# Layer 1 of a two-layer gated cross-attention kernel: the router works on raw rows with centred weights, and the side work of the steps is ordered anew

**Trace summary.** How to read it: one execution, slowest core, us unless ns; L and a number is a source line. 1 busy time by engine, 2 the same in 40 slices (tenths; PEclk the granted TensorE clock), 3 DMA queues, 4 the chain that set the end, 5 groups by cost and what they waited for, 6 DMA issues and landing times.

```text
span 1089.3 us, 15737 instructions
## 1 busy us (share of the span) xinstructions
PE 1029.1 (94%) x5835; PEld 857.7 (79%) x5835; DVE 605.1 (56%) x1069; ACT 515.9 (47%) x1187; POOL 418.2 (38%) x334
## 2 busy tenths in 40 slices
PE   7999999999999999999999999989999888897498
PEld 5888878888888888888888888867878666675486
DVE  6722345555555555555555556855657578986543
ACT  4322355555555555555555545643132477776232
POOL 1400333333333333333333323644305377675254
PEclk9999999999999999999999999999999979998599
DMA  8836622222222222222222222421001111112220
GB/s 289 245 106 196 196 92 88 88 87 86 81 87 84 82 83 84 86 87 88 88 87 88 87 88 78 127 68 59 1 1 58 59 49 50 49 60 80 69 96 21
DMA packets 80698, 97.87 MB, mean 90 GB/s; under 512 B 8670, under 2 KB 43230, under 8 KB 80624
## 3 DMA queue, kind: packets, MB, share of 16 engines
q1 hardware_dynamic: 78224, 92.66, 27.2%
q0 software_dynamic: 2400, 4.21, 1.2%
HBM read 77.70 MB, written 22.81 MB: 92 GB/s over the span
## 4 chain that ended last, share of the span: by engine, by line
PE 83%; DVE 7%; issue 3%; ACT 3%; POOL 2%; DMA 2%; SPq 0%; POOLq 0%; DVEq 0%; ACTq 0%
PE PS L438 23%; PE PS L439 23%; PE PS L440 23%; PE PS L1687 5%; PE PS L1998 4%; DVE max L1443 2%; POOL work L792 1%; DVE work L1436 1%; PE PS L1861 1%; PE PS L1582 1%; PE PS L1874 1%; PE PS L1912 1%; PE PS L1977 1%; PE PS L1846 1%; DMA work<-in_ctxT 1%
## 5 line engine op out<-in xcount | busy, mean ns | idle before, releaser
L438 PE MATMUL PS<-arena 128*128 128x512 f32 (+1 forms) x1016 | 375.8, 370 | 16.3 <-DVE arena L1150 8.0
L440 PE MATMUL PS<-arena 128*128 128x512 f32 (+1 forms) x1016 | 371.1, 365 | 0.0
L439 PE MATMUL PS<-arena 128*128 128x512 f32 (+1 forms) x1000 | 365.1, 365 | 0.0
L730 POOL TENSOR_TENSOR work<-work,rinv 128x1024 f32<-128x1024 f32 x64 | 121.2, 1894 | 337.2 <-DVE rinv L1252 337.2
L438 PEld LDWEIGHTS PS<-arena 128*128 128x128 f32 x1016 | 193.0, 190 | 52.5 <-DVE arena L1150 9.5
L440 PEld LDWEIGHTS PS<-arena 128*128 128x128 f32 x1016 | 192.9, 190 | 31.1
L439 PEld LDWEIGHTS PS<-arena 128*128 128x128 f32 x1000 | 190.4, 190 | 28.3
L940 ACT ACTIVATE work<-PS,nmax 128x256 f32<-128x256 f32 x256 | 118.9, 469 | 67.7 <-DVE nmax L1236 67.7
L1236 DVE TENSOR_REDUCE nmax<-PS 128x2 f32<-128x512 f32 x128 | 87.7, 686 | 76.7 <-PE PS L440 76.7
L933 ACT CAST arena_end<-PS 128x512 fp32r<-128x512 f32 x64 | 37.5, 586 | 178.1 <-PE PS L440 178.1
L438 PE MATMUL PS<-arena,arena_end 128*128 128x512 f32 x264 | 108.9, 413 | 2.2 <-DVE arena_end L1245 1.5
(11 more groups left out here) (171 smaller groups left out, 1337.5 us busy)
## 6 DMA issues: line engine op xcount, KB each, us to landing
arena<-Kscr SPq DMA_DIRECT2D x64, 256.0 KB, 3.0
arena<-Vscr SPq DMA_DIRECT2D x64, 256.0 KB, 2.6
raw<-in_Wq SPq DMA_DIRECT2D x32, 256.0 KB, 3.6
Kscr<-arena SPq DMA_DIRECT2D x32, 256.0 KB, 2.8
Vscr<-arena SPq DMA_DIRECT2D x32, 256.0 KB, 2.9
raw<-in_Wo SPq DMA_DIRECT2D x32, 256.0 KB, 3.6
raw<-in_expertT SPq DMA_DIRECT2D x32, 256.0 KB, 2.8
XR<-XW SPq DMA_DIRECT2D x8, 257.0 KB, 4.0
```

The costliest lines, as they stand in the source:

```text
L438: pe.matmul(acc, w[0], m[0], start=first, stop=False)
L439: pe.matmul(acc, w[0], m[1], start=False, stop=False)
L440: return pe.matmul(acc, w[1], m[0], start=False, stop=last)
L730: pool.tensor_tensor(pr, pr, rinv[:, c % 2, :].unsqueeze(2).broadcast_to([P, QUAD, KEYS]), ALU.mult).then_inc(p_norm, 1)
```

**Old kernel.**

| what | value |
|---|---|
| time, median of 3 (range) | 1090.65 us (1090.33 to 1091.06) |
| the profiled execution | 1091.01 us, span 1089.3 us, mean granted clock 0.978 |
| busy: PE / DVE / ACT / POOL | 94% / 56% / 47% / 38% |
| chain that ended last: PE / DVE / issue | 83% / 7% / 3% |
| a pair of steps, 924.4 to 939.8: PE / DVE / ACT / POOL busy | 13.73 / 13.51 / 11.81 / 10.82 us, granted clock 1.00 |
| 1013.1 to 1024.6 (ranks, sorting, indices): PE / DVE busy | 4.61 / 6.53 us, granted clock 0.50 |
| 1024.6 to 1031.2 (first gathers): PE / DVE busy | 1.17 / 2.39 us, granted clock 0.50 |

**Task.**

```python
# layer 1 attention (32 heads of 16, 8 kv groups, masked), then
x = x + tanh(g_xattn[1]) * xattn1(layernorm(x), ctx, ctx, w_q, w_k, w_v, w_out, mask)
# layer 1 experts: every token goes to one of 8
xf = layernorm(x).reshape(-1, 512)
gate_logits = xf @ gate_w.T + gate_b
selected = argmax(softmax(gate_logits))
y[t] = xf[t] @ expert_w[selected[t]].T + expert_b[selected[t]]
x = x + tanh(g_ffn[1]) * y
# layernorm(x) = (x - mean) / sqrt(var + 1e-5)
```

**Modification.** The gate no longer reads normalised rows. Its weights are centred once (the column sums, divided by 512, are taken off), the raw rows of X are transposed and multiplied with them, and the logits are scaled by the row's rstd as the bias is added. `norm_rows` on ScalarE falls away. The side work of the steps stands in another order on TensorE, VectorE and ScalarE. The ranks are made in one round behind the last block, TensorE gets 34 matmuls whose results nobody reads (`keep_warm`), the tile's expert numbers are made ahead of the wait for the index matmuls, and for the first tiles ScalarE and TensorE take the second tile's row later.

```diff
@@ ScalarE
-            def norm_rows(b): ... activation(hrow <- X, Identity, bias=nbias, scale=rstd)
             def normT_copy(b):
                 act.wait_ge(ln_T, 3 * B + b + 1)
+                act.wait_ge(o1_T, b + 1)
                 act.copy(hrow[:, b % 2, :], task_bank(b)).then_inc(g1_xt, 1)
-            for k in range(QUADS1 + 3):
-                probs_copy(k - 1, 0)
-                probs_copy(k - 1, 1)
-                if k == QUADS1 + 1: rowsT_high(B - 1)
-                if second is not None: normT_copy(second)
-                late_high ...; exp1(k, 0); copy rows1(k - 1) <- bank[6]
-                rowsT_high(next first)
-                exp1(k, 1)
-                if first is not None: norm_rows(first)
-                expert_high of EX_STEPS[k]
+            for k in range(QUADS1 + 2):
+                if k % 2 == 0 and k < QUADS1: expert_highs(k)
+                if k == QUADS1 + 1: rowsT_high(B - 1)
+                if second is not None: normT_copy(second)
+                probs_copy(k - 1, 0)
+                if k % 2 and k < QUADS1 - 1: expert_highs(k)
+                probs_copy(k - 1, 1)
+                rowsT_high(next first)
+                late_high ...; exp1(k, 0); copy rows1(k - 1) <- bank[6]
+                if k >= QUADS1 - 1: expert_highs(k)
+                exp1(k, 1)
             tile_norm(0)
-            tile_norm(1)
             for j in range(TILES):
                 tile_high(j)
+                if j == 0:
+                    tile_norm(1)
                 if j + 2 < TILES:
                     tile_norm(j + 2)
@@ VectorE
                 if part == 0:
-                    done = dve.tensor_tensor(logit1[:, :], task_bank(b)[:, 0:NE], gb1[:, :], ALU.add)
+                    dve.wait_ge(ln_rstd, 3 * B + b + 1)
+                    done = dve.scalar_tensor_tensor(out=logit1[:, :], in0=task_bank(b)[:, 0:NE], scalar=rb[:, b, 0:1],
+                                                    in1=gb1[:, :], op0=ALU.mult, op1=ALU.add)
-            steps: mask_add(k,0); rowsT_low(first); rows(k-2); maxima1(k,0); part 1; mask_add(k,1); part 2;
-                   maxima1(k,1); residual1(first); parts 3..5; choose(second,0)
+            steps: rowsT_low(first); [k == 1: gw1 <- gw1 - sums / D]; mask_add(k,0); maxima1(k,0); rows(k-2);
+                   choose(second,0); mask_add(k,1); maxima1(k,1); parts 1..5 of third; residual1(first)
-            ranks(0, B - 2, ...); ranks(B - 2, B - 1, ...); ranks(B - 1, B, ...)
+            ranks(0, B, ranked)
-            dve.wait_ge(idx_mm, 1)
-            link(dve.tensor_scalar(infof, bank[0][:, 64:64 + TILES], float(NOBODY), None, ALU.add))
-            dve.tensor_copy(idxs[:, 0:TILES], infof).then_inc(idx_made, 1)
-            dve.wait_ge(idx_made, 1)
             link(dve.tensor_scalar(infof, blockf, -1.0, float(NE + 1), ALU.mult, ALU.add))
             dve.tensor_copy(tile_block[0:1, 0:TILES], infof[0:1, :]).then_inc(blocks_made, 1)
+            dve.wait_ge(blocks_made, 1)
+            dve.wait_ge(idx_mm, 1)
+            link(dve.tensor_scalar(infof, bank[0][:, 96:96 + TILES], float(NOBODY), None, ALU.add))
+            dve.tensor_copy(idxs[:, 0:TILES], infof).then_inc(idx_made, 1)
@@ TensorE
-            def norm_T(b): wait y1_acc; ln_transpose(3 * B + b)        # hrow, after ln_row
+            def rows_of_X(b):
+                pe.wait_ge(y1_acc, b + 1)
+                for k in range(KT):
+                    mm = pe.transpose(task_bank(b)[:, k * P:(k + 1) * P], X[:, b, k * P:(k + 1) * P], ident[:, :])
+                mm.then_inc(ln_T, 1)
+            def gate_sums():
+                pe.wait_ge(ln_lo, 3 * B)
+                for k in range(KT):
+                    mm = pe.matmul(bank[7][:, 0:NE], V1w[:, D1:D1 + 1].broadcast_to([P, P]), gw1[:, k, :],
+                                   start=k == 0, stop=k == KT - 1)
+                mm.then_inc(gs_mm, 1)
-            steps: scores(k); rows_T(first); rows_back(k-2); probs_T(k-1,0); rows_out(first); probs_T(k-1,1);
-                   norm_T(second); values(k-1,0); values(k-1,1); gate1(second)
+            steps: [k == 1: gate_sums()]; scores(k); rows_of_X(second); [odd: rows_back(k-2)]; probs_T(k-1,0);
+                   gate1(second); [even: rows_back(k-2)]; rows_out(first); probs_T(k-1,1); rows_T(next first);
+                   values(k-1,0); values(k-1,1)
+            def keep_warm(n):
+                for _ in range(n):
+                    pe.matmul(bank[6], identr, blocks[:, NE - 5, 0, 0, :], start=True, stop=True)
             rows_back(QUADS1 - 1)
             rows_T(B - 1)
-            norm_T(B - 2); rank(0, B - 2); rows_out(B - 1); gate1(B - 2); rank(B - 2, B - 1); norm_T(B - 1); gate1(B - 1)
-            rank(B - 1, B)
+            rows_of_X(B - 2)
+            rows_out(B - 1)
+            gate1(B - 2)
+            rows_of_X(B - 1)
+            gate1(B - 1)
+            pe.wait_ge(o1_row, QUADS1)
+            keep_warm(5)
+            pe.wait_ge(g1_part, CHOICE * B)
+            pe.matmul(bank[2][:, 0:(B + 1) * NE], ones, chosen.rearrange("p b e -> p (b e)"), start=True, stop=False)
+            mm = pe.matmul(bank[2][:, 0:B * NE], before, oneh.rearrange("p b e -> p (b e)"), start=False, stop=True)
+            mm.then_inc(g1_rank, 1)
+            keep_warm(9)
             ... index matmuls ...
+            keep_warm(20)
             tile_transpose(0)
             for j in range(TILES):
-                if j + 1 < TILES:
+                if 0 < j < TILES - 1:
                     tile_transpose(j + 1)
                 ...
                 for k in range(KT):
+                    if j == 0 and k == 2:
+                        tile_transpose(1)
```

More of the change, by code:

```diff
@@ L328, in program @@
         y_done = sem("y_done")
+        gs_mm = sem("gs_mm")
+        gs_made = sem("gs_made")
         g1_xt = sem("g1_xt")
@@ L1070, in rowsT_high, with expert_highs @@
                 act.copy(OT1[:, b % 2, 0], task_bank(b).rearrange("p (k t) -> p k t", k=KT)).then_inc(o1_hi, 1)
[L1072 to L1076, removed]
             def normT_copy(b):
                 act.wait_ge(ln_T, 3 * B + b + 1)
+                act.wait_ge(o1_T, b + 1)
                 act.copy(hrow[:, b % 2, :], task_bank(b)).then_inc(g1_xt, 1)
-            for k in range(QUADS1 + 3):
-                first, second, _ = tasks1(k)
-                if 1 <= k <= QUADS1:
-                    probs_copy(k - 1, 0)
-                if 1 <= k <= QUADS1:
-                    probs_copy(k - 1, 1)
+            def expert_highs(k):
+                for n in range(*EX_STEPS[k]):
+                    expert_high(n)
+            for k in range(QUADS1 + 2):
+                second = tasks1(k)[1]
+                if k % 2 == 0 and k < QUADS1:
+                    expert_highs(k)
                 if k == QUADS1 + 1:
@@ L1091, in _ @@
                     normT_copy(second)
+                if 1 <= k <= QUADS1:
+                    probs_copy(k - 1, 0)
+                if k % 2 and k < QUADS1 - 1:
+                    expert_highs(k)
+                if 1 <= k <= QUADS1:
+                    probs_copy(k - 1, 1)
+                if tasks1(k + 1)[0] is not None:
+                    rowsT_high(tasks1(k + 1)[0])
                 if k < 2:
@@ L1099, in _ @@
                     act.copy(rows1(k - 1), bank[6]).then_inc(o1_copy, 1)
-                if tasks1(k + 1)[0] is not None:
-                    rowsT_high(tasks1(k + 1)[0])
+                if k >= QUADS1 - 1:
+                    expert_highs(k)
                 if k < QUADS1:
                     exp1(k, 1)
[L1104 to L1107, removed]
+            normT_copy(B - 1)
+            for n in range(26, 28):
+                expert_high(n)
             act.wait_ge(eb_loaded, 32)
             act.copy(ebias_r, ebias).then_inc(eb_hi, 1)
-            norm_rows(B - 1)
-            normT_copy(B - 1)
             for n in range((NE - 1) * KT, NE * KT):
@@ L1410, in ranks @@
                 link(dve.tensor_reduce(rankr[:, first:last], sq, AX_X, ALU.add))
-                above = scratch[:, 64:64 + n * B].rearrange("p (b f) -> p b f", b=n)
+                above = scratch[:, 128:128 + n * B].rearrange("p (b f) -> p b f", b=n)
                 link(dve.tensor_tensor(above, starts.unsqueeze(1).broadcast_to([P, n, B]),
@@ L1468, in residual1 @@
                 ln_stats(3 * B + b)
-            for k in range(QUADS1 + 3):
+            for k in range(QUADS1 + 2):
                 first, second, third = tasks1(k)
[L1473 to L1476, removed]
+                if first is not None:
+                    rowsT_low(first)
+                if k == 1:
+                    dve.wait_ge(gs_mm, 1)
+                    dve.scalar_tensor_tensor(out=gw1[:, :, :], in0=bank[7][:, 0:NE].unsqueeze(1).broadcast_to([P, KT, NE]),
+                                             scalar=-1.0 / D, in1=gw1[:, :, :], op0=ALU.mult, op1=ALU.add
+                                             ).then_inc(gs_made, 1)
@@ L1478, in _ @@
```

(70 more changed lines are left out.)

**Predicted.** TensorE and VectorE nearly fill layer 1's attention loop, then one serial chain runs to the first expert tile. Terms -3.5 -3.2 -1.2 +1.2 -1.5 +0.7 -2 -1.2 +0.3 = -10.4 us gave 1080.0 us, range 1075 to 1087.

**Outcome.** The kernel now needs 0.9% less time.

The changed kernel took 1081.32 us in the median (1080.47 to 1081.80, 4 runs), the kernel before in the same comparison 1090.86 us (1090.33 to 1092.16). The ratio is 0.991, with a 95% interval of 0.9893 to 0.9927: 9.5 us faster. The profiled execution took 1081.01 us, its span is 1079.3 us, 10.0 us less than before.

A forecast was written before the change was run, and what follows sets the result against it.

The forecast's parts named there:

- Residual to logits: Behind the loop: raw rows transposed once the residual ends; statistics, rstd and normalised row leave the path, -3.2 us.
- Steady pairs of steps: Layer 1's attention loop: closing VectorE's two stops gains 0.6 us in each of about six pairs, -3.5 us.
- In-order wait for the residual: Loop: TensorE's wait holds up scores by 1.7 us in six pairs; with tail gain eaten, about 1096 us; slower 0.04.
- Last row copy no longer behind ScalarE's casts: Tail: ScalarE's casts no longer stand before the last row copy, -1.2 us.
- One round of ranks and five warming matmuls: Tail: eight blocks of places at once cost +1.2 us; five warming matmuls delay the ranks, +0.7 us.
- Warming: Tail: index matmuls run partly at 2.4 GHz, -1.5 us; a warm clock in the first tile saves -1.2 us.
- First tile earlier by its order: First expert tile: its copy no longer waits for the second tile's row, so it starts earlier, -2 us.
- Centring the gate's weights: Gate sums, the added work for the gate's weights: +0.3 us.

**Why the prediction was right, and where its parts were wrong.**

The kernel got faster because the serial chain between the last attention step and the expert tiles lost 7.0 us, most of it (4.1 us) between the last residual and the last block's logits, and the first six steps of the attention loop lost 4.2 us; 1.4 us went back ahead of the changed code. I forecast 1080.0 us and a gain of 10.4; 9.5 us were measured (1090.86 to 1081.32 us, ratio 0.991, interval 0.9893 to 0.9927). The total stands on errors that cancel: the 3.5 us forecast for the loop came from pairs that did not get shorter, and its place was taken by first steps that I had not looked at, 1.9 us of them in steps 0 and 1, where TensorE's granted clock was 0.86 and where other kernels with the same code got 0.61 to 0.65. To that extent it is luck that the sum came out near.

- **Residual to logits, forecast -3.2 us: measured -4.1 us.** Before, 6.87 us passed from the end of the last residual to the logits, now 2.76 us. The raw rows are transposed at once, and the gate's matmuls run nearer to 2.4 GHz (1.34 us against 1.89). But the prediction gave this gain to the raw rows, and they do not bring it alone: put by themselves into the kernel before, they leave the stretch at 6.98 us, because the round of ranks of the block before stands ahead of the transposes on TensorE. Only raw rows and a single round together free the chain. With normalised rows put back into the changed kernel the stretch took 6.3 us.
- **Steady pairs of steps, forecast -0.6 us each: measured none; a pair went from 15.45 to 15.54 us.** This is the step that failed. I counted VectorE's work at 13.5 us a pair and took its two stops, 1.7 us together, as the reserve. The new order did close the stops, but it moved the one-hot of a chosen block (128x8 elements, both inputs in SBUF) from behind the residual to ahead of it, where GpSimd is subtracting the maxima for 1.9 us. There it takes 1.43 us, not 0.17, and ends within 0.02 us of GpSimd's operation. The trace of the kernel before shows the same once, behind the steps, which I had not noticed: an operation of 128x6 elements took 0.94 us from 999.79 and ended at 1000.73, as GpSimd's ended at 1000.70, where later ones of 128x1 took 0.16 us. With the one-hot and the count behind it put back behind the residual, and all else as changed, a pair took 14.14 us and the kernel 1074.46 us (0.9837 of before), 6.9 us less than the changed kernel; the five pairs together were 7.0 us shorter. The Trainium skill, "SBUF — State Buffer", section "SBUF: two separate sides", says that VectorE and GpSimd share one pair of SBUF ports as an exclusive lock, which a VectorE operation with two SBUF inputs contends for when GpSimd's operation reads SBUF, and that the loser stands until the other is done; the trace agrees, with a wait of 1.26 us in each of five pairs.
- **First steps, no gain forecast beyond those pairs: measured -4.2 us up to step 6.** A pair in which no block is chosen yet (steps 4 and 5) fell from 15.38 to 13.45 us, and to 13.5 us in every other kernel with the raw rows and the new order. That is what the two yield where no one-hot stands still; with 0.4 us in steps 2 and 3 it makes 2.3 us. The other 1.9 us lie in steps 0 and 1, where TensorE's granted clock was 0.86, not 0.63. In three kernels with the same code in these steps the clock was 0.61 to 0.65 and they took 13.0 to 14.0 us, not 12.0, so this part can't be put down to the order.
- **In-order wait for the residual, the way to a slower kernel: it was real, and cheap.** TensorE waits 1.2 us before each block's raw rows, within time that it had to spare. With normalised rows in the same place it waits up to 4.2 us, the pairs take 19 to 22 us, the mean granted clock there falls to 0.85 and the kernel takes 1115.50 us. So the new order stands on the raw rows. Alone in the old order the raw rows bring 3.5 us (0.9968 of before, interval 0.9955 to 0.9981), through pairs of 14.75 us: ScalarE's row of 0.8 us no longer stands ahead of the copies of the probabilities, and TensorE's wait for these falls from 1.4 to 0.7 us a pair. In the changed kernel, whose pair is 15.54 us, this gain is not seen.
- **Last row copy no longer behind ScalarE's casts, forecast -1.2 us: measured -1.3 us.** The product behind it ran partly at 2.4 GHz, where it had run nearly all at 1.2 GHz, which brought most of another 0.8 us.
- **One round of ranks and five warming matmuls, forecast +1.9 us: measured +1.9 us** from logits to index matmuls, 6.13 to 8.04 us; the places of eight blocks take 1.22 us, not 0.29.
- **Warming, forecast -1.5 us in the index matmuls and -1.2 us in the first tile.** Without the 34 matmuls the kernel took 1084.69 us (0.9929). By the trace they are worth about 2 us net between the steps and the second tile, where I had them at 2.0 (2.7 less the 0.7 of delayed ranks); 1.9 us of the remaining difference lie in steps 0 and 1, at a granted clock of 0.63. The index part depends on the execution. The index matmuls took 2.32 us where TensorE had stood idle for 1.43 us behind the nine warming matmuls, and 3.59 us in another profile of the changed kernel, where it had stood idle for 4.34 us.
- **First tile earlier by its order, forecast -2 us: this mechanism gave nothing.** With both engines' order of before put back for the first two tiles, the kernel took 1080.98 us (0.9898), the same. The second row had been late before because the issue of its gather took 3.24 us; now it takes 1.14 us. The twenty warming matmuls, 7.5 us long, hold the first tile instead: its row is ready at 1019.55, they end at 1021.04. The stretch still lost 1.4 us. Why the issue was slow in the one trace was not tried; VectorE's weight splits ran beside it in both kernels.
- **Centring the gate's weights, forecast +0.3 us:** VectorE's part takes 0.18 us, in step 1, and is not seen as a loss of its own.

The 1.4 us ahead of the first step, where no code differs, arose between 139 and 146 us of the span, and the profiles of all seven other executions show the steps beginning 1.3 to 3.2 us later than the one trace of before. I can't say why.

**What to carry to other kernels.**

When an engine's stops are closed by a new order, it runs at its own sum of work, so look at what each small operation now stands beside: a VectorE operation with both inputs in SBUF, however small, is best kept away from GpSimd's large operations on SBUF. Two cuts in one serial chain may pay only together, so ask what stands next in the queue of each engine before a term is given to one of them. Matmuls that only keep TensorE's clock up should fill the wait and end before the next operands are ready; a fixed number does this badly, as nine of them lasted 3.81 us at 1.2 GHz and 2.33 us at 2.4 GHz. Before a gain is put down to a change, compare the same stretch in every kernel that has the same code there.

**What the runs showed of the hardware.**

- A 128x8 operation of VectorE with two SBUF inputs took 0.17 us alone and 1.43 us beside a 1.9 us operation of GpSimd, ending with it; reductions, PSUM reads with one SBUF input (0.74 us for 128x512) and the casts beside the same kind of operation kept their times.
- It goes both ways. Behind the steps of the changed kernel two weight splits of VectorE (128x512, two SBUF inputs) meet two of GpSimd. VectorE's second, begun at 995.87, took 1.79 us, where it takes 0.68 alone, and GpSimd's second, begun at 997.07, took 1.74 us, where it takes 1.31.
- With the one-hot put back behind the residual, the count behind it, with two SBUF inputs as well, took 0.17 us at 959.92 while GpSimd's power of 128x1 is shown from 959.89 to 960.44. So not every such pair stands still, as far as GpSimd's rough spans show.
- TensorE's granted clock over the index matmuls was 0.81 in one execution and 0.50 in another of the same kernel, with nine warming matmuls ahead of them in both; TensorE had stood idle for 1.43 us in the first and for 4.34 us in the second.
